# Attention and mixture of experts: mask and value matmuls in tiles of 64 instead of 32

### Which function is being tuned?

```
logits = einsum('bhqd,bhkd->bhqk', q, k) * SCALE
masked = where(mask, logits, -1e9)
weights = softmax(masked) * mask
weights = weights / maximum(weights.sum(-1), 1e-9)
x = x + einsum('bhqk,bhkd->bhqd', weights, v).transpose(...) @ Wo.T
x = x + ffn(layernorm(x))      # top 2 of 7 experts, and a shared expert
```

### What was edited?

The mask is kept once for all 64 rows of a sequence instead of in two parts of 32 rows. The selection matrix is 64x64, and a bank and sequence take one mask matmul (64 rows of the array) instead of two (32 rows each). The values are weighed with 64 queries to a matmul, one for each sequence and pair of heads, instead of 32. Fewer selections are made by GpSimd at the start, and the mask's load is a third as large.

```diff
-            for g in range(G):
-                rows = slice(g * 32, (g + 1) * 32)
-                pool.affine_select(out=row_select[rows, :, :], in_=row_select[rows, :, :], compare_op=ALU.not_equal,
-                                   fill=1.0, base=0, pattern=[[-32, 2], [1, S]], channel_multiplier=-1)\
+            for half in range(2):
+                rows = slice(half * S, (half + 1) * S)
+                pool.affine_select(out=row_select[rows, :], in_=row_select[rows, :], compare_op=ALU.not_equal,
+                                   fill=1.0, base=0, pattern=[[1, S]], channel_multiplier=-1)\
...
-                for c in range(2):
-                    for b in range(2):
-                        for g in range(G):
-                            rows = slice(g * 32, (g + 1) * 32)
-                            pe.matmul(bank[g][b * S:(b + 1) * S, 0:J * S], row_select[rows, c, :],
-                                      mask_bias[rows, c, :].unsqueeze(1).to_broadcast([32, J, S]),
-                                      start=(c == 0), stop=False, tile_position=(g * 32, b * S))
+                for b in range(2):
+                    for g in range(G):
+                        rows = slice(g % 2 * S, (g % 2 + 1) * S)
+                        pe.matmul(bank[g][b * S:(b + 1) * S, 0:J * S], row_select[rows, :],
+                                  mask_bias[rows, :].unsqueeze(1).to_broadcast([S, J, S]),
+                                  start=True, stop=False, tile_position=(g % 2 * S, b * S))
...
-                    for quarter in range(4):
-                        rows = slice(quarter * 32, (quarter + 1) * 32)
+                    for b in range(2):
+                        rows = slice(b * S, (b + 1) * S)
                         ins = pe.matmul(bank[6][rows, pair * W:(pair + 1) * W], probs_t[:, pair, rows],
-                                        v_block[:, slot, quarter // 2, pair, :, :].rearrange("p a d -> p (a d)"),
-                                        start=True, stop=True, tile_position=(0, quarter * 32))
+                                        v_block[:, slot, b, pair, :, :].rearrange("p a d -> p (a d)"),
+                                        start=True, stop=True, tile_position=(0, b * S))
...
-            dve.tensor_scalar(mask_bias[:, :, :], mask_rows[:, 0:2, :], -1.0, 1e9 / SCALE, ALU.add, ALU.mult)\
+            dve.tensor_scalar(mask_bias[:, :], mask_rows[:, :], -1.0, 1e9 / SCALE, ALU.add, ALU.mult)\
```

More of the change, by code:

```diff
@@ L96, in xattn_moe @@
         centre = sb("centre", [P, P])
-        row_select = sb("row_select", [P, 2, S], BF16)
-        mask_rows = sb("mask_rows", [P, 3, S], U8)
-        mask_bias = sb("mask_bias", [P, 2, S], BF16)
+        row_select = sb("row_select", [P, S], BF16)
+        mask_rows = sb("mask_rows", [P, S], U8)
+        mask_bias = sb("mask_bias", [P, S], BF16)
         row_any = sb("row_any", [P, 1])
@@ L326, in _ @@
             sp.dma_start(xc_t[:, 0, :, :], turned[:, 0, :, :]).then_inc(turned_loaded[0], 16)
-            sp.dma_start(mask_rows[:, :, :], mask).then_inc(mask_loaded, 16)
+            sp.dma_start(mask_rows[:, :], mask).then_inc(mask_loaded, 16)
             sp.dma_start(x_sb[:, 0:GROUP, :], x_tiles[:, 0:GROUP, :]).then_inc(x_loaded[0], 16)
@@ L389, in _ @@
             pool.wait_ge(pool_step, 4)
-            for g in range(G):
-                rows = slice(g * 32, (g + 1) * 32)
-                pool.affine_select(out=row_select[rows, :, :], in_=row_select[rows, :, :], compare_op=ALU.not_equal,
-                                   fill=1.0, base=0, pattern=[[-32, 2], [1, S]], channel_multiplier=-1)\
+            for half in range(2):
+                rows = slice(half * S, (half + 1) * S)
+                pool.affine_select(out=row_select[rows, :], in_=row_select[rows, :], compare_op=ALU.not_equal,
+                                   fill=1.0, base=0, pattern=[[1, S]], channel_multiplier=-1)\
                     .then_inc(rows_selected, 1)
-            pool.wait_ge(rows_selected, G)
+            pool.wait_ge(rows_selected, 2)
             for half in range(2):
@@ L562, in score @@
                     pe.wait_ge(mask_ready, 2)
-                    pe.wait_ge(rows_selected, G)
+                    pe.wait_ge(rows_selected, 2)
                 at_least(pe, k_spread, n + 1)
                 at_least(pe, shift_ready, n)
-                for c in range(2):
-                    for b in range(2):
-                        for g in range(G):
-                            rows = slice(g * 32, (g + 1) * 32)
-                            pe.matmul(bank[g][b * S:(b + 1) * S, 0:J * S], row_select[rows, c, :],
-                                      mask_bias[rows, c, :].unsqueeze(1).to_broadcast([32, J, S]),
-                                      start=(c == 0), stop=False, tile_position=(g * 32, b * S))
+                for b in range(2):
[4 more added lines that the diff above has]
+                                  start=True, stop=False, tile_position=(g % 2 * S, b * S))
                 for b in range(2):
@@ L941, in _ @@
             dve.wait_ge(mask_loaded, 16)
-            dve.tensor_scalar(mask_bias[:, :, :], mask_rows[:, 0:2, :], -1.0, 1e9 / SCALE, ALU.add, ALU.mult)\
+            dve.tensor_scalar(mask_bias[:, :], mask_rows[:, :], -1.0, 1e9 / SCALE, ALU.add, ALU.mult)\
                .then_inc(mask_ready, 1)
-            dve.tensor_reduce(row_any[:, :], mask_rows[:, 2, :], X, ALU.max).then_inc(mask_ready, 1)
+            dve.tensor_reduce(row_any[:, :], mask_rows[:, :], X, ALU.max).then_inc(mask_ready, 1)
             dve.wait_ge(mask_ready, 3)
@@ L1297 @@
     w_by_in = np.stack([np.asarray(w).T for w in (L0_xattn_Wq, L0_xattn_Wk, wv, L0_xattn_Wo)], axis=1)
-    mask = np.asarray(mask_SxS2_bk0)
-    by_row = np.stack([np.tile(mask[0:32], (4, 1)), np.tile(mask[32:64], (4, 1)), np.tile(mask, (2, 1))], axis=1)
+    by_row = np.tile(np.asarray(mask_SxS2_bk0), (2, 1))
     given = [x, turned, by_row, w_by_in, L0_ffn_ln_g, L0_ffn_ln_b,
```

### What does the profiler show before the change?

The page is one execution under the profiler, slowest core; times in us unless marked ns, Lnnn a source line. Parts: engine busy times, 40 slices in busy tenths (PEclk is TensorE's granted clock), DMA queues, the critical chain, the costliest instruction groups (busy, mean ns, idle before and its releaser), DMA issues.

```text
span 323.7 us, 11935 instructions
## 1 busy us (share of the span) xinstructions
PE 277.1 (86%) x4969; PEld 235.2 (73%) x4969; DVE 225.5 (70%) x514; ACT 156.9 (48%) x309; POOL 141.7 (44%) x281
## 2 busy tenths in 40 slices
PE   3598988999998988976699999999999999999700
PEld 2477776777876777755477887788888999999700
DVE  4859887999988877893586848975546676666200
ACT  3168666777777766884552253212124434443100
POOL 6445444455544444570151011101017778655564
PEclk9969999999999999999599999999999999999955
DMA  7911333233333330001222011101002323223222
GB/s 203 282 41 36 101 102 96 83 103 109 114 97 91 85 90 15 4 17 55 67 82 62 2 32 32 34 0 32 22 14 74 85 82 47 28 25 34 26 24 24
DMA packets 26822, 20.66 MB, mean 64 GB/s; under 512 B 2496, under 2 KB 23744, under 8 KB 26768
## 3 DMA queue, kind: packets, MB, share of 16 engines
q1 hardware_dynamic: 23072, 17.14, 18.4%
q0 software_dynamic: 3696, 2.76, 6.6%
HBM read 14.25 MB, written 5.64 MB: 61 GB/s over the span
## 4 chain that ended last, share of the span: by engine, by line
PE 62%; DVE 11%; issue 10%; DMA 7%; POOL 5%; ACT 3%; POOLq 1%; SPq 0%; DVEq 0%; ACTq 0%
PE turned_probs L584 10%; PE turned_probs L713 8%; PE bank L599 7%; DMA out_rows<-ye,to_row 5%; PE scores L694 5%; PE scores L576 5%; PE scores L696 4%; PE scores L695 4%; POOL out_rows L533 4%; PE bank L671 4%; PE scores L570 4%; PE bank L554 3%; PE bank L615 2%; PE bank L550 2%; DVE gated L1177 2%
## 5 line engine op out<-in xcount | busy, mean ns | idle before, releaser
L870 ACT ACTIVATE silu<-scores 128x512 f32<-128x512 f32 (+1 forms) x60 | 32.4, 540 | 87.2 <-PE scores L696 83.3
L1177 DVE TENSOR_TENSOR gated<-silu,scores 128x512 f32<-128x512 f32 (+1 forms) x60 | 36.9, 615 | 34.4 <-ACT silu L870 31.4
L462 POOL TENSOR_TENSOR k_masked<-qk,slot_mask 128x512 f32<-128x512 f32 x32 | 33.3, 1042 | 57.6 <-issue 42.1
L694 PE MATMUL scores<-unit_parts,w_high 128*128 128x512 f32 (+1 forms) x120 | 49.3, 411 | 5.0 <-DVE unit_parts L1031 3.8
L958 DVE TENSOR_REDUCE row_max<-scores 128x16 f32<-128x1024 f32 x32 | 39.2, 1224 | 16.3 <-PE scores L576 15.9
L789 ACT ACTIVATE probs_t<-turned_probs 128x1024 f32<-128x1024 f32 x32 | 32.8, 1024 | 35.1 <-PE turned_probs L584 35.1
L713 PEld LDWEIGHTS turned_probs<-w_sb,gated 128*128 128x128 f32 x352 | 45.4, 191 | 4.0 <-DVE gated L1177 2.1
L713 PE MATMUL turned_probs<-w_sb,gated 128*128 128x128 f32 x352 | 46.7, 275 | 0.5 <-DVE gated L1177 0.4
L696 PE MATMUL scores<-unit_parts,w_low 128*128 128x512 f32 (+1 forms) x120 | 44.0, 367 | 0.0
L695 PE MATMUL scores<-unit_parts,w_high 128*128 128x512 f32 (+1 forms) x120 | 44.0, 366 | 0.0
L533 POOL DMA_INDIRECT out_rows<-ye,to_row x21 | 32.7, 1558 | 17.3 <-DMA out_rows<-ye,to_row 12.7
(11 more groups left out here) (181 smaller groups left out, 477.2 us busy)
## 6 DMA issues: line engine op xcount, KB each, us to landing
w_sb<-in_w SPq DMA_DIRECT2D x21, 256.0 KB, 2.8
xc_t<-in_turned SPq DMA_DIRECT2D x32, 128.0 KB, 2.2
normed<-t_sb SPq DMA_DIRECT2D x8, 256.0 KB, 2.4
out_rows<-x_sb SPq DMA_DIRECT2D x8, 256.0 KB, 2.3
x_sb<-in_x SPq DMA_DIRECT2D x2, 256.0 KB, 4.1
x_sb<-in_x SPq DMA_DIRECT2D x1, 512.0 KB, 5.1
shared_room<-normed,from_row POOLq DMA_INDIRECT x21, 2.6
out_rows<-ye,to_row POOLq DMA_INDIRECT x21, 3.3
```

What stands on the lines that cost most here:

```text
L462: pool.tensor_tensor(k_masked[:, par, :, :], qk[:, par, 1, :].unsqueeze(1).to_broadcast([P, J, P]), slot_mask[:, :].unsqueeze(2).to_broadc ...
L694: pe.matmul(into, w_high[:, m % 2, k, columns], high, start=True, stop=False)
L1177: dve.tensor_tensor(gated[:, n % 2, f, 0:width], silu[:, f % 2, 0:width], bank[2 * (f % 2) + 1][:, 0:width], ALU.mult).then_inc(gated_read ...
```

### How long did it take before?

| | before |
|---|---|
| time, median of 3 runs | 322.36 us (321.77 to 322.94) |
| the profiled execution, its time and its span | 325.46 us, 323.7 us |
| busy: TensorE, VectorE, ScalarE, GpSimd | 277.1, 225.5, 156.9, 141.7 us |
| attention stage, roughly | 20 to 148 us |
| mean granted clock of TensorE, 40 to 140 us / 140 to 160 us | 1.00 / 0.87 of full |
| an expert matmul of line 696 just ahead of 159.5 us / about 166 us | 0.43 / 0.23 us |

### What was expected?

TensorE was taken to bound attention at 4.00 us a step; saving 0.29 (weighing) and 0.1 (gaps) leaves VectorE bounding at 3.78, 0.22 less. Over 32 steps: 322.4 - 6.5 = 315.9 us, range 311.5 to 321.0.

### Did it help?

Slower: a run takes 1.6% more time than it did.

The changed kernel takes 328.37 us, median of 4 runs (327.12 to 328.40), the kernel before 322.65 us in the same comparison (321.77 to 324.19). The ratio is 1.0163, with a 95% interval of 1.0116 to 1.0209: 1.6% slower. That rests on four executions of each; one later execution of the kernel before, in no comparison with the changed one, took 328.63 us.

The account below looks back on a forecast made before the run.

Parts of the forecast that it names:

- What bounds the attention: Attention stage, 32 tiles: TensorE's own work fills the 4.00 us step, with VectorE close behind at 3.73 us.
- VectorE would take over: Attention step: with TensorE near 3.6 us, VectorE's 3.73 us bounds, 3.78 with small waits, 0.22 less than 4.00.
- The mask: Mask matmuls of a step: 8 records at twice the share in place of 16, 0.30 to 0.40 us, nothing saved.
- The weighing: Weighing the values, each step: 32 records of 64 columns take 0.45 to 0.60 us, likeliest 0.55, saving 0.29.
- The way to slower: Weighing stays at 0.84 us, mask grows 0.1 us per step: 325.6 us; chance of slower 0.06.
- The gaps: TensorE's "issue" waits, placed in the weighing, 0.31 us in one step: a third fewer instructions halve them, saving 0.1.
- The sum: Whole kernel: 0.22 us less per step, put at 6.5 us over 32 steps, 322.4 - 6.5 = 315.9 us.

### Why was the prediction wrong?

It forecast 315.9 us, 2% faster, because TensorE's step would shrink by 0.39 us until VectorE bound it. The kernel became 1.6% slower. Two terms of its sum for TensorE's step were wrong: the weighing, forecast at 0.55 us, took 1.04, and a cost between mask and scores was not in the sum at all. The main cause of the slowdown is the second: the change put a change of tile shape, 64x64 to 32x64, between the mask's matmuls and those of queries and keys. That makes the latter 0.62 us in place of 0.43, in each of 32 steps, 6.1 us. With the values' half of the change alone, the kernel took 321.4 us, 0.75% faster than before; with the mask's half added, 328.4. In that faster kernel, whose mask is in the old tiles, one more matmul of a single column of zeros between mask and scores, in a 64x64 tile, gave the same 0.62 us and 329.4 us; in a 32x64 tile it gave 0.48 and 321.4 (one execution each).

- **What bounds the attention: TensorE.** Right. It was busy 91.5 of 100 us before and 100.0 after. That VectorE would take over, at 3.73 us a step, never came: TensorE's step grew to 4.20. The 3.73 was also read from one stretch of 20 us; over 100 us VectorE worked 3.64 a step.
- **The mask: 0.30 to 0.40 us, nothing saved.** Right for the mask itself, 0.35. The prediction priced the piece and not its border. It had no term for what the next group, untouched by the diff, would wait: its weights no longer load beside the mask's matmuls, and that is 0.19 us. This is the step that failed and turned the sign.
- **The weighing: 0.55 us in place of 0.84, since a record costs little that depends on its columns.** This step failed too and is the largest miss, 0.49 us: it took 1.04. With only the values' half of the change the kernel took 321.4 us and not 315.9, so this term alone used up most of the forecast gain, though it did not make the kernel slower. The prediction compared matmuls of 18 and 7 moving columns, both with 32 columns of weights and four tiles; the change doubled the weights' columns and halved the tiles. With the 32-query matmuls ordered to alternate between two column tiles, a record with 32 columns of weights took 16.1 ns; with 64 columns on two tiles it took 32.6. Halving the count gained nothing, and going from four tiles to two cost 0.20 us. The way to slower that the prediction named, weights of twice the columns at twice the cost, had the first half of this, at 0.84 us, and not the second; it was given 0.06.
- **The gaps: 0.31 us in one step, halved by fewer instructions, 0.1 saved.** Mis-sized, and they went for another reason. They were 0.37 us a step over the stage of the profiled execution (a mean step of 4.18 us against 3.81 without a gap), and all of them went. Nor do they sit in the weighing alone: of TensorE's waits for "issue" in that stretch 2.7 us stood in front of weighing matmuls and 4.1 in front of others. With the weighing ordered into one column tile, no instruction fewer, they went as well; at 13.1 ns a weighing record they took 8.5 us of 100, at 16.1 ns 1.2, and at 28.6 ns none. That they hid in the mean step also made the forecast's 4.00 us, read from three steps, too small.
- **The sum.** The forecast's own sum has a slip: 0.22 us over 32 steps is 7.0 us, not 6.5. What was measured adds up so: 0.20 + 0.19 a step over 32 steps is 12.5 us, and the stretch after the last tile grew by 2.2. The medians differ by 5.7, so by this estimate the gaps gave back 9.0 us, 0.28 a step; the profiled execution of before, 2.8 us over its median, shows more.

Of the 2.2 us after the last tile, some 0.6 is an estimate for the three weighings that are left there, at 0.20 each. The rest is open. From the last mask to the first matmul of the shared expert the kernels with 64-query weighing took 18.2 us (the whole change), 18.3 (that half alone) and 17.0 (with a matmul of zeros added, in both shapes); those with 32-query weighing took 16.0 (before), 16.2 (on two column tiles by turns) and 19.5 (one column tile at a time). In the two longest of the first group the granted clock is 0.66 in a stretch of 5 us where before shows 1.00, but what sets off its earlier fall was not tried.

### What carries over to other kernels?

Count the changes of tile shape on TensorE, not only its instructions: neighbours of one shape overlap their weight loads with the matmuls in front, and a border of shapes costs here 0.19 us (the one that the change added) or 0.27 for two (the pair around a one-column matmul). Merging small matmuls gained nothing here, where independent tiles already hid each other's cost; give the width of the weights and the number of tiles a term each. And take the mean step from many steps, since a gap need not fall into the few that one looks at: three steps gave 4.00 us here and 26 gave 4.18.

### What did the runs show that was not expected?

- Time of a weighing record with 18 moving columns: 13.1 ns with 32 columns of weights over four column tiles, 16.1 over two, 28.6 in one, and 32.6 with 64 columns of weights over two.
- Gaps called "issue" at 13.1 ns a record (8.5 us idle in 100), 1.2 at 16.1 and none at 28.6, with the same number of instructions. They do not follow TensorE's average rate either: 2892 records in 100 us at 16.1 ns, 2851 at 13.1. A weighing longer by 0.2 us a step cost next to nothing: 322.7 us in one execution for 1.03 us in place of 0.84. What holds TensorE up in the gaps was not tried.
- Reordering the same matmuls, without a change of count, moved the kernel from 323 to 345 us (weighing in one column tile at a time) and from 328 to 353 us (mask and scores by turns, three borders of shapes in place of one and half the tiles in each turn), one execution each.
